# DLRM tower on eight cores: the first table looked up ahead of every gathered unit, and dots in 64x64 products

## The edit

The plan puts the two chunks of table n into step 2n, not 2n + 1, and within a step the lookup stands ahead of the unit's transposes on TensorE. So the first lookup comes before the first unit, and dots begin at step 8 instead of 9. And each 128x128 product of a quad becomes two products of 64x64, each of a pair of samples, which write partitions 0 to 63 and 64 to 127 of the same PSUM tile, both in columns 0 to 63.

```diff
--- before.py
+++ after.py
@@ -53,6 +53,7 @@
 Q = P // QUAD
 QUADS = TILES * Q
 GROUP = 4
+PAIR = 2 * N_FEAT
 GROUPS = QUADS // GROUP
 TILE_GROUPS = Q // GROUP
 
@@ -74,8 +75,8 @@
 
 
 
-LOOK_AT = {2 * n + 1: (2 * n, 2 * n + 1) for n in range(N_LOOK)}
-DOTS_FROM = 2 * N_LOOK - 1
+LOOK_AT = {2 * n: (2 * n, 2 * n + 1) for n in range(N_LOOK)}
+DOTS_FROM = 2 * N_LOOK - 2
 QUADS_A_STEP = 5
 
 
@@ -381,9 +382,10 @@
                         pe.wait_ge(z_by_dve, g - 1)
                         pe.wait_ge(z_by_act, g - 1)
                     for h in range(HALVES):
-                        rows = XT[:, h, QUAD * q:QUAD * (q + 1), :].rearrange("p b f -> p (b f)")
-                        last = pe.matmul(dots_ps[g % 2][:, place, :], rows, rows,
-                                         start=(h == 0), stop=(h == HALVES - 1))
+                        for p in range(QUAD // 2):
+                            rows = XT[:, h, QUAD * q + 2 * p:QUAD * q + 2 * (p + 1), :].rearrange("p b f -> p (b f)")
+                            last = pe.matmul(dots_ps[g % 2][PAIR * p:PAIR * (p + 1), place, 0:PAIR], rows, rows,
+                                             start=(h == 0), stop=(h == HALVES - 1))
                     if place == GROUP - 1:
                         last.then_inc(dots_done, 1)
 
@@ -494,8 +496,8 @@
 
             first = GROUP * g % Q
             for j in samples:
-                own = slice(N_FEAT * j, N_FEAT * (j + 1))
-                done = engine_copy(Z[own, :, first:first + GROUP].rearrange("p m q -> p q m"), dots_ps[g % 2][own, :, own])
+                lanes, own = slice(N_FEAT * j, N_FEAT * (j + 1)), slice(N_FEAT * (j % 2), N_FEAT * (j % 2 + 1))
+                done = engine_copy(Z[lanes, :, first:first + GROUP].rearrange("p m q -> p q m"), dots_ps[g % 2][lanes, :, own])
             return done
 
         @block.vector
```

## What the kernel has to compute

```python
e = jnp.stack([tbl_0[ids[:, 0]], tbl_1[ids[:, 1]], ..., tbl_31[ids[:, 31]]], axis=1)   # 2048 x 32 x 256, f32
dots = jnp.einsum('bnd,bmd->bnm', e, e)          # all pairs of the 32 rows of a sample
z = dots[:, iu, ju]                              # i < j: 496 numbers a sample
h = jnp.concatenate([z, dense_ctx], axis=1)      # 512
h = jnp.maximum(h @ W_top1 + b_top1, 0.0)        # 512
h = jnp.maximum(h @ W_top2 + b_top2, 0.0)        # 256
y = h @ W_top3
```

## The kernel as it stood

| what | value |
|---|---|
| median time of 3 runs | 115.45 us (115.1 to 115.57) |
| the profiled execution: its own time | 115.06 us |
| its span, slowest core (all cores) | 113.3 us (111.3 to 113.3) |
| TensorE matmul busy | 102.6 us, 91% |
| weight loads busy | 93.4 us, 82% |
| VectorE, ScalarE busy | 38.7 us, 36.9 us |
| GpSimd busy | 72.9 us, 64% |
| granted TensorE clock, 0 to 11 us | 1.00 |
| granted TensorE clock, 11 to 21 us | 0.51 |
| granted TensorE clock, from 21 us | 0.99 to 1.00 |
| chain that ended last: TensorE, DMA | 81%, 11% |
| chain, by line: lookup L369, dots L385, unit transposes L342 | 33%, 26%, 11% |

### Its profile

The page is one execution under the profiler, slowest core; times in us unless marked ns, Lnnn a source line. Parts: engine busy times, 40 slices in busy tenths (PEclk is TensorE's granted clock), DMA queues, the critical chain, the costliest instruction groups (busy, mean ns, idle before and its releaser), DMA issues.

```text
span 113.3 us, 1810 instructions; the slowest of 8 cores (111.3 to 113.3 us)
## 1 busy us (share of the span) xinstructions
PE 102.6 (91%) x682; PEld 93.4 (82%) x682; DVE 38.7 (34%) x94; ACT 36.9 (33%) x108; POOL 72.9 (64%) x117
## 2 busy tenths in 40 slices
PE   3994159999999999999989999999999999977992
PEld 3983147889878888898879999999999989975990
DVE  0007800034323223010025363648714354447321
ACT  4400020026035035042222545376534165544021
POOL 4788988888888888898888888888889300000000
PEclk9999555799999999999999999999999999999999
DMA  5698999999999972233222332233223300000000
GB/s 56 194 231 208 223 233 250 205 249 207 255 215 379 365 240 75 64 97 94 85 65 81 93 93 72 75 93 93 78 69 93 93 0 0 6 0 0 0 0 0
DMA packets 4382, 13.96 MB, mean 123 GB/s; under 512 B 1763, under 2 KB 1764, under 8 KB 3621
## 3 DMA queue, kind: packets, MB, share of 16 engines
q1 hardware_dynamic: 1782, 6.78, 25.0%
q0 software_dynamic: 2592, 7.08, 22.2%
HBM read 13.85 MB, written 0.00 MB: 122 GB/s over the span
## 4 chain that ended last, share of the span: by engine, by line
PE 81%; DMA 11%; ACT 2%; POOL 1%; issue 1%; DVE 1%
PE bank L369 33%; PE dots_ps L385 26%; PE xt_ps L342 11%; DMA X<-joined,rows_sb 9%; PE bank L411 7%; PE bank L423 3%; DMA ids_sb<-ids 2%; PE bank L431 1%; POOL X L321 1%; ACT Z L604 1%; PE dots_ps L356 1%; ACT XT L604 1%; PE xt_ps L402 0%; DVE XT L489 0%; DVE T L529 0%
## 5 line engine op out<-in xcount | busy, mean ns | idle before, releaser
L321 POOL DMA_INDIRECT X<-joined,rows_sb x54 | 51.5, 954 | 15.3 <-POOL pace L319 13.6
L369 PE MATMUL bank<-onehot,stage 125*128 125x256 f32 x160 | 38.0, 399 | 0.0
L369 PEld LDWEIGHTS bank<-onehot,stage 125*128 125x128 f32 x160 | 31.9, 202 | 4.7
L385 PE MATMUL dots_ps<-XT 128*128 128x128 f32 x256 | 31.9, 276 | 1.0 <-DVE XT L489 0.6
L385 PEld LDWEIGHTS dots_ps<-XT 128*128 128x128 f32 x256 | 30.1, 192 | 1.7 <-DVE XT L489 0.8
L513 DVE TENSOR_TENSOR onehot<-dots_ps,row_of 125x1024 f32<-125x1024 f32 x10 | 12.0, 1222 | 28.6 <-PE bank L369 20.2
L342 PE MATMUL xt_ps<-ident,X 128*128 128x128 f32 x108 | 16.5, 280 | 5.1 <-DMA X<-joined,rows_sb 5.1
L319 POOL MEMSET pace<- 128x320 f32 x53 | 20.0, 378 | 0.1
L342 PEld LDWEIGHTS xt_ps<-ident,X 128*128 128x128 f32 x108 | 12.7, 143 | 6.8 <-DMA X<-joined,rows_sb 5.9
L604 ACT ACTIVATE XT<-xt_ps 128x432 f32<-128x432 f32 (+27 forms) x52 | 12.4, 323 | 16.6 <-PE xt_ps L342 15.0
L604 ACT ACTIVATE Z<-dots_ps 32x128 f32<-32x128 f32 x32 | 12.4, 387 | 14.8 <-PE dots_ps L385 12.2
(11 more groups left out here) (35 smaller groups left out, 21.4 us busy)
## 6 DMA issues: line engine op xcount, KB each, us to landing
stage<-tbl SPq DMA_DIRECT2D x5, 896.0 KB
w_sb<-w SPq DMA_DIRECT2D x1, 1024.0 KB
X<-joined,rows_sb POOLq DMA_INDIRECT x54, 11.0
stage<-tbl SPq DMA_DIRECT2D x5, 104.0 KB
w_sb<-w SPq DMA_DIRECT2D x1, 512.0 KB
ids_sb<-ids SPq DMA_DIRECT2D x1, 54.0 KB, 1.8
ids_row<-ids_looked SPq DMA_DIRECT2D x1, 5.0 KB
dense_sb<-dense_ctx SPq DMA_DIRECT2D x1, 16.0 KB
```

The lines of the kernel that those rows point to most:

```text
L321: pool.indirect_dma_start(X[:, g % X_RING, :], None, joined, bass.IndirectOffsetOnAxis(rows_sb[:, g:g + 1], 0)).then_inc(gathered[g], 16)
L369: last = pe.matmul(look_ps[n % 2][h], chunk_of(q)[:, r, h * P:(h + 1) * P], onehot[q % ONEHOT_RING][0:TABLE_P, r, :], start=(c == 0 and r ...
L385: last = pe.matmul(dots_ps[g % 2][:, place, :], rows, rows, start=(h == 0), stop=(h == HALVES - 1))
```

## On the chip

Run time went up by 3.5%.

The changed kernel takes 119.26 us (median of 6 runs; 119.03 us the lowest), against 115.21 us for the kernel before (6 runs): ratio 1.0347, 95% interval 1.0307 to 1.0388. It is slower.

A forecast was written before the change was run, and what follows sets the result against it. TensorE, almost never idle from 15.7 us, was taken to set the end. Serial dots gave 115.45 - 6.5 + 1 = 110 us, overlapping dots 106 at the gathers' floor; partial overlap gave 108.0 us, range 105.0 to 111.5 us.

The forecast's parts named there:

- The lookup ahead of the gathers: First lookup on TensorE, moved ahead of unit 0: start at 12 instead of 16.39 us, 4.4 us; with clock recovery about 6.5 us.
- a shorter cold stretch: TensorE's clock at the first lookup: less idle time lets it recover earlier, worth up to 2.55 us.
- The dots at up to half the price: Dots on TensorE, 28.5 us for 64 quads: if the array's halves work at once, up to half, 14 us, goes.
- The floor of the gathers: Last gather issued at 88.18 us, landing perhaps 2 us later, then a 13.45 us tail: span about 104, time near 106.
- the two gains of the sum: Earlier lookups, about 6.5 us, and overlapping narrow dots, up to 14 us, not all of which could be cashed.
- the sum's assumption: Narrow dots on TensorE: serial, the same or 1 to 2 us more, time 110; overlapping, up to half off, time 106.
- The prediction's way to the slow side: Dots: unhidden weight loads or array drains make 28.5 us become 43, time about 123 us; chance of slower 0.07.

## Looking back

### Why the prediction was wrong

The cause of the measured outcome, 119.26 us where 115.21 us was the time before: the narrow products hand TensorE a matmul record every 35 ns, and while GpSimd issues the gathers of the table rows, TensorE is not kept going at that rate on some cores. The slowest core managed 38 records of the dots from 55 to 60 us, where a core without stalls managed 114 (the wide kernel's pace was worth 75). With the gathers left out in that stage all eight cores ended at 98.1 to 99.7 us, in place of 104.5 to 117.5 us in the changed kernel and 104.0 to 122.9 us in the one with narrow dots alone (leaving gathers out also lifts the floor that they set at 104.5 us, but the spread of 13 us and more is gone).

**The lookup ahead of the gathers: right.** The prediction took a start at about 12 us, a shorter cold stretch, and 6.5 us in all. The first lookup starts at 10.07 us, as soon as its one-hot chunk is ready, and the second 6.95 us earlier than before. The cold clock was hardly shortened for it (8.83 us, where 9.46 us was paid before and 6.91 us is the warm time). With this move alone the kernel took 110.15 us against 114.66 us, 4.5 us less; of the lead, about 2 us are not seen again in the time.

**The dots at up to half the price: right on a core without stalls, and mis-sized.** Five quads (four samples each) went from 2.23 to 1.31 to 1.39 us, 38 to 41% less instead of 50%. With both products in the same half of the array (of the 64 partitions that they write) the record took 62 ns instead of 33 to 35, so it is the two halves at once that pay. The Trainium skill, "TensorE: Matmul & The Clock Gate", § Why this matters for your kernels, says that small products written to distinct column groups run at once; the trace agrees, with a factor of 1.8. Part of the gain goes back at once: the four transposes of a gathered unit right behind narrow dots take 0.59 us, behind wide ones took 0.44 us. By the Trainium skill's "TensorEngine Tiling (Array Packing)", § Key Properties, a change of tiling mode drains TensorE; the 0.15 us more at each change agrees with that.

**The floor of the gathers: right, and reached by most cores.** The prediction put the span at about 104 us where the gathers bound. Cores 4 to 7 end at 104.5 to 105.9 us; on core 4 the chain leads through the last gather. There is some luck in the number: that gather landed 3.5 us after its issue and not 2 us, and the tail behind it took 12.7 us and not 13.45 us. Even on core 4 the clock falls to half: TensorE was busy for 0.79 us of the two from 83 to 85 us, and from 85 to 90 us the clock was 0.50. Where the gathers bind, the earlier lookups are worth nothing: with narrow dots and the old order four cores ended at 104.0 to 104.3 us all the same. So the two gains of the sum do not add up there.

**The failed step** is the sum's assumption that the narrow dots cost between half and the full price, so that the time ends between 106 and 110 us, the same on each core. It took TensorE as fed at any rate, and one core for all eight. The runs showed in its place a stall that no row of the kernel before has: with the narrow dots alone the kernel took 125.07 us against 114.66 us, with cores 0 to 3 at 104.0 to 104.3 us and core 7 at 122.9 us. The prediction's way to the slow side, narrow products at half again the cost and 123 us, had the right sign and the wrong reason. It blamed weight loads or draining; both would show on all cores, and four cores have the narrow dots at full speed.

**How the loss adds up.** In the changed kernel, core 1 and core 3 have the same idle time without a wait ahead of the dots' weight loads (11.3 and 11.2 us; 3.6 us on core 4). Core 1 ends at 112.1 us, 7.6 us after core 4. That much, with only one slice at half clock, is close to the 7.7 us of extra idle. Core 3 ends another 5.4 us later, and what sets it apart is the clock: seven slices at half (20.6 us) against one on core 1. The gaps left TensorE idle, its clock fell, and full-width work in that stretch, such as a unit's transposes, took 1.05 us instead of 0.59 us. That division between stalls and clock is read from two cores of one execution; no run separated the two. It is no rule either: core 4's end is set by its gathers and not by TensorE, and with the narrow dots alone a core with 11.6 us of such idle time, 8 us more than the cores without stalls, and a clock of 0.957 ended 15 us after one of those (119.3 against 104.3 us).

**What is not settled.** What a gather takes from TensorE is open: the delivery of its instructions, or the recording of them, since every execution here was recorded by the profiler. As to the first, core 3's instructions come in ten DMA packets, while the dots have thirty idle times without a wait there, so such a break is not one late packet. For the second, the traces hold a hint. Each gather signals its landing 16 times, and on the die that stalls most of these signals are missing from the trace: from 60 to 90 us core 3 of the changed kernel has 68 of them and core 4 all 304; with the narrow dots alone it is 64 on core 7 and 304 on core 0. Where plain loads take the place of the gathers, from 70 to 90 us, core 3 has 208 and core 4 has 219. The same die falls short where nothing stalls, too: in the kernel before (77 on core 1, 304 on core 4) and with the lookup moved alone (72 on core 7, 304 on core 0). So the stalls come on the die whose recording is already short while gathers run. That may be the cause or a second effect of the same thing, and no run here was made without recording: whether the changed kernel would be slower unrecorded is not shown. It is not known why it is cores 0 to 3 in some runs and cores 4 to 7 in others, or why the slowest core is the last of its die each time. Two more narrow ways were not tried: spreading the narrow products between other work, and gathering before the dots begin.

### What to carry to other kernels

A product that is cheaper on one core by its rows can be dearer for the kernel: with eight cores read the spread of the spans first, since the metric is the worst of them. Before matmuls are cut into many short ones (here from one record in 111 ns to one in 35 ns), look at what GpSimd does in the same stretch; gathers beside them held them up, memsets and plain DMA loads did not in the steps where that could be compared. The half that needed no faster stream, the reordered lookup, was worth 4.5 us alone, so a change of two parts is worth timing part by part. And a loss that shows on one die only, under a profiler, is worth a look at what the trace itself is missing there.

### What the runs showed of the hardware

- Beside indirect gathers issued by GpSimd, a fast stream of TensorE products breaks off on the cores of one die (38 records in 5 us against 114). Of 50 breaks on four cores, 19 end 0.5 to 0.8 us after a gather's start and 31 end 0.3 to 0.6 us after the start of the memset behind it. The Trainium skill, "SBUF — State Buffer", § Who interferes with whom, says that only the port pair shared by VectorE and GpSimd causes contention; this stall of TensorE beside GpSimd is outside that rule, though the runs don't show that SBUF is where it arises.
- In each of the eight traces one die holds only part of the landing signals of GpSimd's gathers (68 of 304 in 30 us), with or without stalls; the stalls came on that die alone. The signals of plain loads were nearly all there (208 against 219 in 20 us).
- Two 64-column f32 products in different halves of the array: 33 to 35 ns a record; in the same half: 62 ns; a 128-column one: 111 ns.
- TensorE's granted clock fell from 2.4 to 1.2 GHz at about 61 us on core 3, after TensorE had been busy for 3.9 us of the six from 55 to 61 us, and stayed down for seven slices (20.6 us), though TensorE was busy for seven tenths or more of each of them.
